# Moving small products and norms at the start of a four-layer graph network kernel

### Which function is being tuned?

```python
h = relu(layernorm(x))
# layer one: scores of all pairs, weighted by adj
w = adj * exp((h @ Wq.T + bq) @ (h @ Wk.T + bk).T)
x = x + (w / w.sum(2)) @ (h @ Wv.T + bv)
# layer two
x = x + (adj @ h) @ w1
# layer three
x = x + relu(cat([h, (adj @ h) / max(adj.sum(-1), 1e-6)]) @ W2.T)
# layer four: additive scores, leaky relu, two hops
Xw = h @ Wv3 + bv3
sj, si = Xw @ aw[:d, 0], Xw @ aw[d:, 0]
T = adj * exp(leaky_relu(sj[None, :] + si[:, None] + ab, 0.2))
T = T / (T.sum(-1) + 1e-12)
x = x + relu(h @ Wk[0] + (T @ h) @ Wk[1] + (T @ T @ h) @ Wk[2] + bk.sum(0))
```

### Which lines change?

In FIRST_PE the two `c` steps (layer four's column products from wv3) move from behind `t3` to a place before `T3` and before the t products `u0` to `u3`; 4 of the 32 first warm-up products and 2 of the later ones are dropped, one `w2` is set behind `b1`; `S1` (score) moves ahead of `T6`. All columns now lie in one bank and ScalarE copies them with one instruction. The bias products (`biases`), s0 and the split of layer four's two columns move from VectorE and ScalarE to GpSimd. Norms 0 and 2 are done by VectorE instead of 2 and 3. GpSimd does the power of the third pair of blocks (`N2`) before it splits Wv (`W0`). Wv is loaded before the last quarter of x, wv3 on ScalarE's queue, and adj 1 before bv. The lists of the later layers keep their order, but for `C0` (the split of the columns) in THIRD_POOL.

```diff
-DVE_NORMS = (2, 3)
+DVE_NORMS = (0, 2)
-FIRST_PE = ("w26 w6 T0 T1 w4 w2 w2 M0 M1 T2 b0 T3 b1 o0 u0 u1 u2 u3 J0 T4 J1 T5 S0 T6 J2 T7 J3 S1 t2 t3 c0 c1 J4 "
-            "S2 S3 J5 J6 W0 S4 S5 W1 J7 W2 S6 W3 S7 ...
+FIRST_PE = ("w26 w2 T0 T1 M0 M1 b0 T2 o0 b1 w2 c0 c1 T3 u0 u1 u2 u3 J0 T4 J1 T5 S0 S1 J2 T6 T7 J3 S2 J4 t2 t3 J5 S3 W0 "
+            "W1 S4 J6 J7 S5 W2 S6 W3 S7 ...
-FIRST_ACT = ("n0 n1 H0 H1 M0 M1 H2 H3 q0 c0 n4 t0 t1 n5 H4 R0 R1 H5 n6 n7 H6 R2 H7 R3 A0 E0 E1 t2 P0 ...
+FIRST_ACT = ("n1 H0 M0 n3 M1 H1 c0 H2 H3 q0 n4 n5 t0 t1 R0 R1 n6 H4 A0 H5 n7 E0 E1 H6 H7 R2 R3 P0 E2 ...
-FIRST_DVE = ("b0 i0 i1 n0 i2 i3 H0 n1 H1 i4 N2 N3 m0 i5 n2 m1 i6 i7 q0 H2 H3 n3 t0 t1 H4 R0 R1 H5 H6 R2 H7 R3 A0 "
-            "t2 v0 M0 M1 L0 R4 ...
+FIRST_DVE = ("i0 i1 n0 N0 i2 i3 n1 H0 N2 m0 i4 i5 H1 m1 n2 H2 H3 i6 i7 q0 n3 t0 t1 H4 R0 H5 R1 A0 M0 R2 H6 H7 L0 M1 R3 t2 "
+            "t3 L1 R4 ...
-FIRST_POOL = ("N0 N1 W0 N2 N3 b0 b1 b2 b3 b4 b5 b6 b7")
+FIRST_POOL = ("N0 B0 N1 N2 W0 N3 b0 s0 b1 b2 b3 b4 b5 b6 b7")
-THIRD_POOL = ("N0 N1 N2 N3 N4 N5 N6 N7 W3 W4 K0")
+THIRD_POOL = ("N0 N1 N2 N3 N4 N5 N6 N7 W3 C0 W4 K0")
...
             load_x(sp, 2)
+            sp.dma_start(wv_raw[:], halves(WvT_d)).then_inc(wv_loaded, 16)
             load_x(sp, 3)
-            sp.dma_start(wv_raw[:], halves(WvT_d)).then_inc(wv_loaded, 16)
             load_adj(0)
-            sp.dma_start(wv3_raw[:], halves(wv3T_d)).then_inc(wv3_loaded, 16)
+            load_adj(1)
             sp.dma_start(bv_row[:], bv_d.partition_broadcast(P)).then_inc(bv_loaded, 16)
-            load_adj(1)
...
+            gp.memset(warm[:].bitcast(F32), 0.0).then_inc(warm_set, 1)
...
+            def biases(_):
+                pool.wait_ge(small_loaded, 16)
+                gp.tensor_tensor(bb[:, 0], bq_raw, bk_raw, ALU.mult).then_inc(bias_done, 1)
+                gp.tensor_tensor(aws[:], aw_raw[:, 0], aw_raw[:, 1], ALU.add).then_inc(bias_done, 1)
+                pool.wait_ge(bias_done, 2)
+                gp.tensor_tensor(bb[:, 1], bv3_raw, aws[:], ALU.mult).then_inc(bias_done, 1)
+            def score_bias(_):
+                pool.wait_ge(cols_done, 1)
+                gp.tensor_tensor(s0[:], s_col, ab_raw, ALU.add).then_inc(s0_done, 1)
+            def split_columns(_):
+                link(gp.tensor_copy(wk2[0][:, :, D:D + 2], aw_cols))
+                link(gp.tensor_tensor(wk2[1][:, :, D:D + 2], aw_cols, wk2[0][:, :, D:D + 2].bitcast(F32), ALU.subtract))
...
             act.dma_start(wq_raw[:], halves(Wq_bq_d)).then_inc(qk_loaded, 16)
+            act.dma_start(wv3_raw[:], halves(wv3T_d)).then_inc(wv3_loaded, 16)
...
             def columns(_):
-                act.wait_ge(setup_pe, 2)
-                sc.copy(tc[:], ps[:, COLUMN_BANKS[0], 0:FB]).then_inc(cols_done, 1)
-                sc.copy(g0[:], ps[:, COLUMN_BANKS[0], 8:9]).then_inc(cols_done, 1)
-                act.wait_ge(small_loaded, 16)
-                sc.activation(s0[:], ps[:, COLUMN_BANKS[0], 9:10], ACT.Identity, bias=ab_raw).then_inc(cols_done, 1)
+                act.wait_ge(cols_pe, COLUMNS)
+                sc.copy(cols[:], ps[:, COLUMN_BANK, 0:4 * FB]).then_inc(cols_done, 1)
...
-            def biases(_):
-            def more_columns(_):
...
+            def score_column(fb):
+                pe.wait_ge(wv3_loaded, 16)
+                for ob in range(FB):
+                    last = mm(ps[:, COLUMN_BANK, 2 * (FB + fb):2 * (FB + fb + 1)], wv3_raw[:, ob, blk(fb)], aw_raw[:, :, ob],
+                              start=False, stop=ob == 1, skip_group_check=True)
+                if fb == FB - 1:
+                    last.then_inc(cols_pe, 1)
```

More of the change, by code:

```diff
@@ L54 @@
-FIRST_DVE = ("b0 i0 i1 n0 i2 i3 H0 n1 H1 i4 N2 N3 m0 i5 n2 m1 i6 i7 q0 H2 H3 n3 t0 t1 H4 R0 R1 H5 H6 R2 H7 R3 A0 "
-             "t2 v0 M0 M1 L0 R4 t3 M2 A1 M3 L1 L2 R5 R6 M4 L3 A2 R7 L4 M5 M6 L5 L6 M7 A3 M8 L7 L8 M9 L9 x0 x1 s0 "
-             "s1 x2 A4 x3 s2 s3 M10 M11 M12 L10 L11 M13 L12 B0 L13 A5 M14 B1 A6 M15 B2 B3 L14 L15 A7")
-FIRST_POOL = ("N0 N1 W0 N2 N3 b0 b1 b2 b3 b4 b5 b6 b7")
-BLOCKS_POOL = ("N0 N1 N2 N3 N4 N5 N6 N7 W1 W2")
-THIRD_POOL = ("N0 N1 N2 N3 N4 N5 N6 N7 W3 W4 K0")
-BLOCKS_PE = ("b0 b1 b2 b3 a3 d4 d5 c4 c5 d6 c6 c7 d7 f4 f5 e4 P0 P1 f6 P2 P3 e5 T0 e6 e7 f7 J0 T1 T2 P4 P5 P6 T3 "
-             "P7 J1 J2 J3 T4 T5 F0 T6 F1 J4 J5 T7 F2 F3 J6 J7 F4 F5 F6 F7")
@@ L62 @@
[L62 to L69, removed]
@@ L70 @@
-WEIGHTS_DVE = ("X0 S0 X1 S1 X2 X3 S2 S3 H0 X4 H1 X5 S4 S5 X6 R0 H2 H3 S6 X7 S7 H4 H5 R1 R2 R3 H6 H7 R4 R5 R6 R7 P0 "
-               "P1 W0 W1 P2 P3 W2 W3 P4 P5 W4 W5 D0 P6 P7 W6 Y0 Y1 Y2 Y3 W7")
+FIRST_PE = ("w26 w2 T0 T1 M0 M1 b0 T2 o0 b1 w2 c0 c1 T3 u0 u1 u2 u3 J0 T4 J1 T5 S0 S1 J2 T6 T7 J3 S2 J4 t2 t3 J5 S3 W0 "
+            "W1 S4 J6 J7 S5 W2 S6 W3 S7 W4 W5 S8 S9 W6 W7 S10 S11 W8 W9 S12 S13 S14 W10 W11 S15 W12 W13 a0 a1 a2 W14 W15")
+FIRST_ACT = ("n1 H0 M0 n3 M1 H1 c0 H2 H3 q0 n4 n5 t0 t1 R0 R1 n6 H4 A0 H5 n7 E0 E1 H6 H7 R2 R3 P0 E2 R4 t2 P1 t3 R5 E3 P2 "
+            "E4 R6 A1 A2 P3 P4 A3 E5 R7 P5 E6 P6 E7 P7 E8 P8 E9 P9 E10 A4 A5 N0 E11 E12 P10 N1 P11 P12 B0 N2 N3 B1 E13 "
+            "P13 A6 E14 B2 E15 A7 B3 P14 P15")
@@ new lines @@
+FIRST_DVE = ("i0 i1 n0 N0 i2 i3 n1 H0 N2 m0 i4 i5 H1 m1 n2 H2 H3 i6 i7 q0 n3 t0 t1 H4 R0 H5 R1 A0 M0 R2 H6 H7 L0 M1 R3 t2 "
+            "t3 L1 R4 R5 M2 L2 R6 M3 M4 L3 L4 R7 M5 A1 L5 M6 A2 A3 M7 L6 L7 M8 M9 L8 L9 x0 x1 s0 s1 x2 A4 x3 s2 s3 M10 "
+            "M11 M12 L10 L11 M13 L12 B0 L13 A5 M14 B1 A6 M15 B2 B3 L14 L15 A7")
+FIRST_POOL = ("N0 B0 N1 N2 W0 N3 b0 s0 b1 b2 b3 b4 b5 b6 b7")
+BLOCKS_POOL = ("N0 N1 N2 N3 N4 N5 N6 N7 W1 W2")
+THIRD_POOL = ("N0 N1 N2 N3 N4 N5 N6 N7 W3 C0 W4 K0")
+BLOCKS_PE = ("b0 b1 b2 b3 a3 d4 d5 c4 c5 d6 c6 c7 d7 f4 f5 e4 P0 P1 f6 P2 P3 e5 T0 e6 e7 f7 J0 T1 T2 P4 P5 P6 T3 P7 J1 J2 J3 T4 T5 F0 T6 F1 J4 J5 T7 F2 F3 J6 J7 F4 F5 F6 F7")
@@ new lines @@
+BLOCKS_ACT = ("N4 N5 B4 N6 B5 B6 N7 B7 A0 A1 n0 H0 n1 A2 A3 n2 H1 H2 R0 n3 H3 R1 n4 R2 n5 n6 H4 R3 n7 H5 H6 H7 R4 R5 R6 R7")
+BLOCKS_DVE = ("x4 s4 x5 x6 s5 s6 x7 s7 B4 B5 B6 B7 A0 A1 X0 S0 X1 S1 X2 S2 X3 S3 H0 A2 A3 X4 H1 X5 H2 S4 S5 H3 R0 X6 X7 S6 R1 S7 R2 H4 H5 H6 R3 H7 R4 R5 R6 R7")
+WEIGHTS_PE = ("O4 O5 T0 T1 O6 J0 J1 T2 T3 O7 J2 J3 T4 T5 G0 I0 J4 J5 T6 T7 G1 J6 J7 G2 I1 G3 G4 G5 G6 G7 V0 V1 V2 V3 V4 V5 V6 V7")
+WEIGHTS_ACT = ("N0 N1 H0 H1 N2 N3 H2 H3 R0 R1 N4 N5 R2 R3 H4 H5 N6 C0 G0 N7 R4 H6 H7 R5 R6 G1 R7 C1 G2 E0 E1 G3 W0 W1 E2 E3 E4 W2 W3 G4 E5 G5 G6 W4 W5 G7 E6 E7 W6 K0 W7 K1 K2 K3")
@@ L72 @@
+WEIGHTS_DVE = ("X0 S0 X1 S1 X2 X3 S2 S3 H0 X4 H1 X5 S4 S5 X6 R0 H2 H3 S6 X7 S7 H4 H5 R1 R2 R3 H6 H7 R4 R5 R6 R7 P0 P1 W0 W1 P2 P3 W2 W3 P4 P5 W4 W5 D0 P6 P7 W6 Y0 Y1 Y2 Y3 W7")
 WEIGHTS_POOL = ("N0 N1 N2 N3 N4 N5 N6 N7 K4 B0 K5 K6 K7 B1")
@@ L163, in gnn_program @@
         minus_half = sb("minus_half", [P, 1])
-        tc = sb("tc", [P, FB])
-        g0 = sb("g0", [P, 1])
+        cols = sb("cols", [P, 4 * FB])
+        tc, g0, s_col = cols[:, 0:FB], cols[:, FB:FB + 1], cols[:, FB + 1:FB + 2]
+        aw_cols = cols[:, 2 * FB:4 * FB].rearrange("p (a n) -> p a n", a=FB)
         s0 = sb("s0", [P, 1])
@@ L183, in gnn_program @@
         neg_done = sem("neg_done")
-        cols_done, wvc_done = sem("cols_done"), sem("wvc_done")
+        bias_done, cols_pe = sem("bias_done"), sem("cols_pe")
+        cols_done, wvc_done, s0_done = sem("cols_done"), sem("wvc_done"), sem("s0_done")
         stored = sem("stored")
@@ L187, in gnn_program @@
         warm_set = sem("warm_set")
-        m_done, mhi_done, col_done = sem("m_done"), sem("mhi_done"), sem("col_done")
-        setup_v, setup_p, setup_pe = sem("setup_v"), sem("setup_p"), sem("setup_pe")
+        m_done, mhi_done = sem("m_done"), sem("mhi_done")
+        setup_v, setup_p = sem("setup_v"), sem("setup_p")
         bn_done, mv_done = sem("bn_done"), sem("mv_done")
@@ L211, in gnn_program @@
         ghi_done, glo_done, glo_late_done = sem("ghi_done"), sem("glo_done"), sem("glo_late_done")
-        SETUP_BB = 2 + 2 + 1 + 3
-        SETUP_M = SETUP_BB + FB
+        SETUP_ONES = 2 + 2 + 1
+        SETUP_M = SETUP_ONES + FB
         SETUP_WVC = SETUP_M + 1
-        SETUP_V = SETUP_WVC + 2
         SETUP_WV = 3 + 2
@@ L220, in gnn_program @@
         SETUP_W2 = SETUP_W1 + 2
-        SETUP_WK2 = SETUP_W2 + 2
+        SETUP_WK2 = SETUP_W2 + 2 + 2
         SETUP_P = SETUP_WK2 + 2 + 2
+        BIASES, COLUMNS = 3, 3
         WEIGHTS = ((wv, wv_raw), (w1, w1_raw), (w2, w2_raw), (wk2, wk2_raw), (wk10, wk10_raw))
@@ L253, in gnn_program @@
         T_BANKS = (2, 3, 2, 3)
-        COLUMN_BANKS = (6, 7)
+        COLUMN_BANK = 6
         WARM_BANK = 7
@@ L439, in _ @@
                     split_weights(j)
+                elif what == "B":
+                    biases(j)
+                elif what == "s":
+                    score_bias(j)
                 elif what == "b":
@@ L451, in _ @@
             for what, j in steps_of(THIRD_POOL):
-                {"N": lambda j: rstds(2, j), "W": split_weights, "K": bias_row}[what](j)
```

(42 more changed lines are left out.)

### What did one profiled run look like?

How to read it: one execution, slowest core, us unless ns; L and a number is a source line. 1 busy time by engine, 2 the same in 40 slices (tenths; PEclk the granted TensorE clock), 3 DMA queues, 4 the chain that set the end, 5 groups by cost and what they waited for, 6 DMA issues and landing times.

```text
span 205.4 us, 3549 instructions; the slowest of 8 cores (203.4 to 205.4 us)
## 1 busy us (share of the span) xinstructions
PE 199.1 (97%) x1298; PEld 181.7 (88%) x1298; DVE 132.0 (64%) x320; ACT 99.0 (48%) x219; POOL 61.0 (30%) x113
## 2 busy tenths in 40 slices
PE   7897999999999999999999999999999999999993
PEld 7896889999999988889889999999989999988883
DVE  2595676596794968427583213988669899530972
ACT  2335847754568912521745220348799995130000
POOL 1135920000075004864369500754000000077000
PEclk9999999999999999999999999999999999999999
DMA  5989824000000272690030023000210000000041
GB/s 102 252 211 214 275 102 102 5 0 0 3 2 0 52 256 78 155 329 28 0 104 2 3 53 151 0 5 0 55 45 7 0 5 0 0 3 0 0 153 51
DMA packets 9456, 14.38 MB, mean 70 GB/s; under 512 B 728, under 2 KB 4448, under 8 KB 9440
## 3 DMA queue, kind: packets, MB, share of 16 engines
q1 hardware_dynamic: 8752, 13.64, 23.3%
q10 hardware_dynamic: 688, 0.53, 1.4%
HBM read 13.11 MB, written 1.05 MB: 69 GB/s over the span
## 4 chain that ended last, share of the span: by engine, by line
PE 86%; POOL 2%; DVE 1%; ACT 1%; issue 1%; POOLq 0%; DVEq 0%; ACTq 0%
PE ps L950 25%; PE ps L951 25%; PE ps L952 24%; PE ps L1046 6%; PE ps L1048 3%; PE ps L971 2%; POOL rstd L379 1%; ACT t_hi L554 1%; ACT h L476 1%; PE ps L935 0%; POOL nmr L381 0%; POOL rstd L401 0%; DVE u L767 0%; DVE u L800 0%; DVE bn L662 0%
## 5 line engine op out<-in xcount | busy, mean ns | idle before, releaser
L476 ACT ACTIVATE h<-x,nmr,rstd 128x256 f32<-128x256 f32 x24 | 14.4, 614 | 26.1 <-POOL nmr L381 26.1
L377 POOL TENSOR_SCALAR ve<-mv 128x1 f32<-128x1 f32 x24 | 5.3, 219 | 71.3 <-DVE mv L664 70.1
L950 PE MATMUL ps<-r,a_hi 128*128 128x258 f32 (+1 forms) x72 | 20.7, 288 | 0.0
L951 PE MATMUL ps<-r,a_hi 128*128 128x256 f32 x72 | 20.4, 283 | 0.0
L952 PE MATMUL ps<-r,a_lo 128*128 128x258 f32 (+1 forms) x72 | 20.3, 281 | 0.0
L1046 PE MATMUL ps<-r,a_hi 128*128 128x512 f32 x56 | 19.7, 395 | 0.0
L951 PE MATMUL ps<-r,p_hi 128*128 128x256 f32 x64 | 18.1, 284 | 0.0
L950 PE MATMUL ps<-r_hi,a_hi 128*128 128x258 f32 x64 | 18.1, 282 | 0.0
L950 PE MATMUL ps<-r,p_hi 128*128 128x258 f32 x64 | 18.0, 282 | 0.0
L952 PE MATMUL ps<-r_hi,a_lo 128*128 128x258 f32 x64 | 18.0, 282 | 0.0
L952 PE MATMUL ps<-r,p_lo 128*128 128x258 f32 x64 | 18.0, 282 | 0.0
(11 more groups left out here) (153 smaller groups left out, 624.0 us busy)
## 6 DMA issues: line engine op xcount, KB each, us to landing
adj_in<-adjT_dram SPq DMA_DIRECT2D x13, 512.0 KB, 12.8
x_in<-x_dram SPq DMA_DIRECT2D x4, 256.0 KB, 7.9
adj_x<-adjT_dram SPq DMA_DIRECT2D x2, 512.0 KB, 9.3
w_raw<-w_dram SPq DMA_DIRECT2D x1, 512.0 KB, 6.4
wk_raw<-wk_dram SPq DMA_DIRECT2D x1, 512.0 KB, 8.2
adj_m<-adjT_dram SPq DMA_DIRECT2D x1, 512.0 KB, 9.6
si<-si_row SPq DMA_DIRECT2D x2, 256.0 KB, 3.3
out_dram<-x SPq DMA_DIRECT2D x1, 512.0 KB, 3.4
```

Source lines behind the costliest of these rows:

```text
L377: gp.tensor_scalar(ve[:, j:j + 1], mv[:, j, 1:2], LN_EPS, 1.0, ALU.add, ALU.mult).then_inc(ve_done, 1)
L476: sc.activation(h[:, (q - 1) % HRING], src[:, j], ACT.Relu, bias=nmr[:, j:j + 1], scale=rstd[:, j:j + 1]).then_inc(h_done, 1)
L950: mm(out, a_hi_, b_hi, start=first, stop=False)
L951: mm(out[:, 0:b_lo.shape[-1]], a_hi_, b_lo, start=False, stop=False)
```

### What were the times without the change?

| | before |
|---|---|
| median of 3 runs | 206.66 us (206.35 to 206.78) |
| span of the profiled execution, slowest core | 205.4 us |
| spans of the 8 cores | 203.4 to 205.4 us |
| TensorE busy | 199.1 us (97%) |
| VectorE busy | 132.0 us (64%) |
| ScalarE busy | 99.0 us (48%) |
| GpSimd busy | 61.0 us (30%) |

### What was predicted before the run?

TensorE was taken as the bound, its early rests caused by a chain beginning on GpSimd. A first score 0.85 us earlier and 0.79 us of columns gave 1.65 us, less 0.2 for waits: 205.2 us, range 204.5 to 206.4.

### Did it help?

Change in run time: +2.1%.

The changed kernel took a median of 211.58 us (210.56 to 212.08, 4 executions) against 206.54 us for the kernel before (4 executions): a ratio of 1.0212 with a 95% interval of 1.0168 to 1.0256. It is slower by about 2%, and its interval does not reach 1. The profiled execution took 211.65 us; its slowest core spans 209.9 us.

What follows compares the result with a forecast made beforehand.

Steps and rivals of the forecast that it cites:

- The way to slower that it named, TensorE waiting for wv3: Early TensorE list: wv3, behind wq on the second queue, comes 2 us late, giving 207.2 us; slower overall had chance 0.10.
- 1.65 us less: Whole kernel: 0.85 us from an earlier first score plus the 0.79 us of column matmuls, before 0.2 off for waits.
- The t products were forecast to start near 14.2 us: TensorE after M: with M ending near 11.5 us, the t products start near 14.2 instead of 13.4, 0.8 us later.
- The first score was forecast to start at 19.3 instead of 20.16 us: After 2.9 us of t products and about 2.2 of projections and transposes, the first score begins 0.85 us earlier.
- The rests of 0.82 and 0.48 us: TensorE's rests between 16.40 and 18.14 and between 18.14 and 20.16, behind a chain beginning on GpSimd; expected to vanish.
- The 0.79 us of column products no longer behind the first score: Layer four's column matmuls, on the path at 27.81 us, leave the full stretch, so their 0.79 us is no longer paid.
- 0.2 us had been put down: Deduction of 0.2 us from the gain for new short waits while the score pipeline fills.
- the power ahead of the split of Wv: GpSimd: the third pair's power, which started at 16.40 us after the wait for Wv and its split, goes first.
- norms 4 and 5 done by 16 us: Norms queued directly before the t splits; both expected by 16 us, where ScalarE's norm had followed the power at 17.49.
- no rest between the t products and the first score: TensorE, early stretch: with power and norms earlier, it was expected not to rest between these two points.
- the cost of 26 instructions in place of 16: TensorE between M and the t products: 26 instructions, about 2.7 us at 0.10 us each; 16 had taken 1.40 us.
- the small operations on GpSimd and ScalarE's single copy are off the path: Operations moved to GpSimd and the one ScalarE copy were claimed to be off the path.

### Why was the prediction wrong?

The prediction was 205.2 us (204.5 to 206.4), faster with a chance of 0.78; the kernel took 211.58 us. The step that failed is one it did not contain: that TensorE would keep its clock. It took every duration from rows at full clock and put the loss of the warm-up products ahead of M at nothing, without a reason. The way to slower that it named, TensorE waiting for wv3, did not happen.

**The main cause is TensorE's clock, lost in two ways.** Counting each core of each execution as one core execution, 75% of those of the changed kernel (24 of 32) had a mean granted clock under 0.995, against 5% before (15 of 320, on two chips). The slowest core of the profiled execution ran at 1.2 GHz from about 9.2 to 22.8 us, did M in 3.80 instead of 2.00 us, and began the t products at 19.05 us, where a core with full clock began at 14.00.

- First, and this is nearly all of the time lost: the diff takes away all eight warm-up products ahead of the M product (six are dropped, two now stand behind it), and its earlier norms and transposes end sooner. TensorE then rests 1.65 to 2.67 us for wq. Taking only those eight products out of the kernel before raised the share of core executions with a mean clock under 0.995 from 6 to 35% on the same chip, with spans of 209 us and more among them, and a median of 210.9 us. Filling the rest of the changed kernel with 20 warm-ups brought it from 211.6 to 207.9 us (from 2.1 to 0.45 per cent above before), and no core execution was under 0.991 any more, where five of 32 had been under 0.98.
- Second, layer four's columns, moved ahead of the t products, make a long row of products of one or two columns: 20 (8 more than before). In that stretch TensorE shows as fully busy and still the clock fell, behind that row or within its last products, at 13.5 to 17 us. Moving only them (and VectorE's split of them), in the kernel before with the new loads, gave a share of 41%, against 8% with those loads alone; moving them behind the second t product in the changed kernel with 20 warm-ups gave 0%, against 36%. Both comparisons are between two chips; on the chip of the 41 and the 0% the kernel before had 3%. Such a fall costs a core about 1 us and the kernel little: with 20 warm-ups it was 0.45% above before with these falls and 0.34% without them, and the intervals overlap.
- The new load order alone, in the kernel before, was harmless: 207.3 us, share 8%.

The Trainium skill, "TensorE: Matmul & The Clock Gate", in the part on what is actually happening, says that a gate sets TensorE's clock to one of two levels from how busy the array has recently been, and that the moment varies since its watch runs freely. The traces agree: only 0.50 and 1.00 appear between transitions, and of two cores of one execution (the changed kernel with eight warm-ups put back), one lost its clock after a rest of 1.84 us and the other kept it after 2.59 us. The same page, in its section on oscillation in real kernels, describes products that run slow after a wait for a load; the 2.28 us wait for wq and the 3.80 us of M behind it are such a case here, after a shorter wait than the page's example, which has about 3 to 5 us.

**The terms of the sum, on cores that kept their clock.** Here the prediction expected 1.65 us less, and the cores show 0.3 to 0.4 (medians of 203.75 against 204.1 us), and these are the luckier cores, on which wq landed early.
- The t products were forecast to start near 14.2 us, 0.8 later than before. They start at 14.00 to 14.12 us; the size was right, but the comparison was with the slowest core of before (13.40). On five of the other seven cores before they started at 12.2 to 13.1 us, so there the delay is about 1 to 1.8 us.
- The first score was forecast to start at 19.3 instead of 20.16 us. It starts at 18.8 to 18.9. But before, 20.16 was the latest of eight cores, of 18.0 to 20.2, with a median of 18.6. The rests of 0.82 and 0.48 us were that core's, 1.3 us together; on the other seven TensorE rested 0 to 0.7 us between 14 and 20.2 us. Expected gain 0.85, found on a typical core: none. The first score on core 6, before and after:

```profile
18.01 0.50 PE L950 MATMUL ps<-ht_hi,t_hi 128*128 128x512 f32 x1
18.77 0.47 PE L949 MATMUL ps<-ht_hi,t_hi 128*128 128x512 f32 x1
```

- The 0.79 us of column products no longer behind the first score: the stretch from the first score to the end shrank by 0.2 to 0.6 us on cores 1, 4 and 6. On two of the three a new wait of 0.39 and 0.61 us took part of it back, for which 0.2 us had been put down. Without these waits the three would show 0.6 to 0.85 us, so the 0.79 was about right.

The wait of TensorE in the changed kernel, core 4, and the timeline of VectorE ahead of it:

```profile
PE ps L949 <- DVE r L719: 0.6, 1, 0.6
```

```profile
22.13 1.82 DVE L843 TENSOR_TENSOR a_lo<-adj_in,a_hi 128x1024 fp32r<-128x1024 f32 x1
23.88 1.23 DVE L829 TENSOR_TENSOR p_work<-p_work,adj_in 128x512 f32<-128x512 f32 x1
...
25.16 0.41 DVE L719 TENSOR_TENSOR r<-ps,r 128x256 fp32r<-128x256 f32 x1
```

The refitted list puts the first adjacency split and product, 3.05 us together, ahead of the projection's low part that TensorE needs for its next projection at 25.71 us.

What was right: the power ahead of the split of Wv (13.4 to 13.6 us on the cores with full clock, against 13.6 to 16.4 before; the 16.40 of the forecast was the latest core), norms 4 and 5 done by 16 us, no rest between the t products and the first score, the cost of 26 instructions in place of 16 (2.6 us from M's end at 11.4 to the t products at 14.0 on core 6; 2.7 was forecast, though 26 times the 0.10 us given there is 2.6), and that the small operations on GpSimd and ScalarE's single copy are off the path: between 8 and 30 us TensorE on core 6 waited for nothing but wq.

What stays open: with every clock full (20 warm-ups, columns between the t products) the kernel was still 0.34% slower than before. M started at a median of 10.0 us there and at 9.4 us in the profile of before, on another chip; I did not separate how much of that the 20 warm-ups make and how much the landing of wq. Also open is what decides, for a given rest, whether a core loses its clock, and which property of the row of small products matters (their number, their one or two columns, or the few transposes among them): the runs only moved eight of them.

### What carries over to other kernels?

Products that compute nothing can carry time: before removing filler work ahead of a load, read from every core how long TensorE will rest there, and count the clock as a term of its own, since on eight cores the unluckiest sets the time. Don't line up many products of one or two columns; here, eight of twenty placed between wide ones were enough to end the late falls. And take the rests that a change is to remove from all cores: the slowest core's rests are the largest by selection.

### What did the runs show that I had not expected?

TensorE can lose half its clock while the profile shows it 100% busy: with 20 warm-ups ahead of M in the changed kernel, the windows of core 6 read 1.00 of 1.00 from 10 to 15 us, and from 15.1 us the clock was 0.50, behind 20 products of one or two columns. Placing eight such products early or late went with shares of affected core executions of 41 and 36% against 8 and 0%. And a loss lasts: core 2 of the changed kernel stayed at 1.2 GHz for 13.6 us, though TensorE was busy without a break from 10.3 us on: 3.8 us with M, then about 5 us with the row of few-column products, transposes and two warm-ups, then with t products.
